# Adaptive mixing and a mixture-of-experts layer on one core: VectorE's adds go ahead of the residual, and TensorE waits once per tile

## The chip, the cores and the metric

The kernel runs on one core of a Trainium2 chip. The metric is the device time of one execution in microseconds (us). TensorE multiplies matrices into the accumulation memory PSUM, VectorE and ScalarE compute element by element, GpSimd helps in the setup, and SyncE issues the transfers between memory and the on-chip buffers. Each engine has its own queue of instructions, which it works off in order; semaphores tie the queues together.

## What is computed

`x` has the shape 128 x 32 x 512, and `cond` is 128 x 128. From `cond` come mixing weights per batch row; `x` is mixed over its 32 channels with them, and a linear layer with a routed low-rank part is added to `x`:

```
att = softmax(mlp(cond))                                # 128 x 8
y   = (att . weight) @ x + att . bias_k                 # mixes the 32 channels
g   = softmax(y @ gate_W.T); keep the best 2 of 8, normalise
h   = (y @ A) * g * 2.0                                 # 64 columns
out = x + y @ W_base.T + h @ B
```

## The kernel before

The batch is cut into 32 tiles of 128 rows (4 batch rows x 32 channels) by 512 columns. Everything about `cond` and the weights is made once at the start. Then each engine has a step per tile; the order within a step and the semaphores between the engines are written out by hand.

**TensorE**, step t: `base` for the right half of the columns and the 72 columns of gate and low-rank part (328 columns wide, 12 matmuls, "base B" below), `turn_hs` of tile t-1 (one transpose), `base` for the left half (256 columns, two of its three terms, 8 matmuls, "base A"), `lora` of tile t-1 (4 matmuls), base A's third term (4 matmuls), and `mix` of tile t+2 (4 calls, 8 matmuls in the trace). `base` has three terms, since the operands are split into a high and a low part to keep precision: high x high, high x low weights, and the low part of `y` (`y_lo`) x high. Base B of tile t writes the PSUM bank that tile t-2 used, so it has to wait until VectorE has read that bank.

**VectorE**, step t: `choose` (L436 to L446, the routing of tile t), `residual` (L450, makes `xb` = x + a per-row term), `finish` of tile t-1 (L476 and L479, two adds of a PSUM bank and `xb` into the output buffer), `scale` (L458 to L468, the low-rank part times the gate, into `hs_parts`), `ylo` of tile t+2 (L423).

**ScalarE**, step t: copies the transposed `hs` (L318), the exponential for the gate (L334), and `y_hi` of tile t+2 (L312). **SyncE**, step t: waits for `out_ready` of tile t-1 and stores its output, then waits for `mixed` and `xb_ready` of tile t and loads the tile t+4 of x into the slot (L193, L197).

The semaphores that matter here count tiles. `yhi_ready` and `ylo_ready` say that the two parts of `y` are there, `ga_done` that base B is done, `lora_done` rises by two per tile (right half, then left half), `half_ready` rises with the first add of `finish` and `out_ready` with the second. TensorE's waits `half_ready, t - 1` and `out_ready, t - 1` are for tile t-2.

Both engines write their first and last tiles out one by one and run the others in a loop of four tiles each: TensorE tiles 4 to 27, VectorE tiles 8 to 27. In the loop the values to wait for come from registers, so there register instructions stand between the others. VectorE writes its last two tiles (30 and 31) in an order of their own: `choose`, `scale`, `residual`, with all `finish` calls at the end.

Of the kernel before, what the change touches and what calls it, by code (L numbers as in the profile page):

```python
# [5 lines left out]
def adaln_moe_ffn_kernel(nc, x, cond, w0, b0, w1, b1, w2, b2, mix_w, mix_b, w_base, gate_w, lora_a, lora_b, out):  # L6
# [21 lines left out]
    GA = ER + E  # L28
# [7 lines left out]
    HALF = D // 2  # L36
    WIDE = D + GA
# [9 lines left out]
    with ctx:  # L47
# [3 lines left out]
        def sem(name):  # L51
            return ctx.enter_context(nc.semaphore(name))
# [61 lines left out]
        ps = ctx.enter_context(nc.psum_tensor("ps", [P, 8, 512], f32))  # L114
# [4 lines left out]
        YT, HT, OA, OB = 0, 2, 4, 6  # L119
# [20 lines left out]
        b_copied, bT_ps, b_hi_ready, b_lo_ready = sem("b_copied"), sem("bT_ps"), sem("b_hi_ready"), sem("b_lo_ready")  # L140
# [10 lines left out]
        yhi_ready, ylo_ready = sem("yhi_ready"), sem("ylo_ready")  # L151
        ga_done = sem("ga_done")
# [3 lines left out]
        lora_done, half_ready, out_ready = sem("lora_done"), sem("half_ready"), sem("out_ready")  # L156
# [200 lines left out]
        def _(dve):  # L357
# [62 lines left out]
            def ylo(t, k):  # L420

                dve.wait_ge(yhi_ready, t + 1)
                nc.vector.tensor_tensor(y_lo[:, k % 2], ps[:, YT + k % 2, :].rearrange("p (c n) -> p c n", c=C),  # L423
                                        y_hi[:, k % 2].bitcast(f32), ALU.subtract).then_inc(ylo_ready, 1)

            def link(ins, t, n):

                ins.then_inc(gate_step, 1)
                dve.wait_ge(gate_step, LINKS * t + n)

            def choose(t, k, bank):

                gp = k % 2
                scalar = agg_b[:, bass.ds(t, 1)]
                dve.wait_ge(ga_done, t + 1)
                link(nc.vector.scalar_tensor_tensor(  # L436
                    out=ga[:, ER:GA], in0=ga_sum[:, ER:GA], scalar=scalar,
                    in1=ps[:, bank, HALF + ER:HALF + GA], op0=ALU.mult, op1=ALU.add), t, 1)
                nc.vector.scalar_tensor_tensor(  # L439
                    out=ga[:, 0:ER], in0=ga_sum[:, 0:ER], scalar=scalar,  # L440
                    in1=ps[:, bank, HALF:HALF + ER], op0=ALU.mult, op1=ALU.add).then_inc(gate_step, 1)
                link(nc.vector.max(top8[:], ga[:, ER:GA]), t, 3)
                link(nc.vector.tensor_copy(taken[:, 0:2], top8[:, 0:2]), t, 4)
                nc.vector.tensor_scalar(gap[:, gp], ga[:, ER:GA], top8[:, 0:1], None, ALU.subtract).then_inc(gap_ready, 1)  # L444
                link(nc.vector.match_replace(rest[:], taken[:], ga[:, ER:GA + 6], LOW), t, 5)
                nc.vector.tensor_tensor(chosen[:], rest[:, 0:E], ga[:, ER:GA], ALU.not_equal).then_inc(gate_step, 1)  # L446

            def residual(t, k, turn):
                dve.wait_ge(x_in[k], 16 * turn + 16)
                nc.vector.scalar_tensor_tensor(out=xb[:, k], in0=w_sum[:], scalar=agg_b[:, bass.ds(t, 1)],  # L450
                                               in1=x_sb[:, k], op0=ALU.mult, op1=ALU.add).then_inc(xb_ready, 1)

            def scale(t, k):

                gp = k % 2
                dve.wait_ge(gate_step, LINKS * t + 6)
                dve.wait_ge(gap_exp_ready, t + 1)
                link(nc.vector.scalar_tensor_tensor(out=gate[:], in0=gap_exp[:, gp], scalar=1.0, in1=chosen[:],  # L458
                                                    op0=ALU.mult, op1=ALU.mult, accum_out=gate_total[:]), t, 7)
                link(nc.vector.reciprocal(gate_inv[:], gate_total[:]), t, 8)  # L460
                nc.vector.scalar_tensor_tensor(  # L461
                    out=hs[:].rearrange("p (e r) -> p e r", e=E), in0=ga[:, 0:ER].rearrange("p (e r) -> p e r", e=E),
                    scalar=gate_inv[:], in1=gate[:].rearrange("p (e a) -> p e a", a=1).to_broadcast([P, E, R]),
                    op0=ALU.mult, op1=ALU.mult).then_inc(hs_step, 1)
                dve.wait_ge(hs_step, 2 * t + 1)
                nc.vector.tensor_copy(hs_parts[:, gp, 0].bitcast(f32r), hs[:]).then_inc(hs_step, 1)
                dve.wait_ge(hs_step, 2 * t + 2)
                nc.vector.tensor_tensor(hs_parts[:, gp, 1], hs[:], hs_parts[:, gp, 0], ALU.subtract).then_inc(hs_ready, 1)  # L468

            def finish(t, k, turn, peeled, bank_a, bank_b):  # L470

                dve.wait_ge(lora_done, 2 * t + 1)
                dve.wait_ge(xb_ready, t + 1)
                if not peeled:
                    dve.wait_ge(stored[k], 16 * turn)
                nc.vector.tensor_tensor(o_sb[:, k, HALF:D], ps[:, bank_b, 0:HALF], xb[:, k, HALF:D],  # L476
                                        ALU.add).then_inc(half_ready, 1)
                dve.wait_ge(lora_done, 2 * t + 2)
                nc.vector.tensor_tensor(o_sb[:, k, 0:HALF], ps[:, bank_a, 0:HALF], xb[:, k, 0:HALF],  # L479
                                        ALU.add).then_inc(out_ready, 1)  # L480
# [10 lines left out]

            def step(t, k, turn, first, last, peeled):
                choose(t, k, OB + k % 2)
                residual(t, k, turn)
                if not first:
                    back = 1 if k == 0 else 0
                    b = (k - 1) % SLOTS
                    finish(t - 1, b, turn - back, peeled, OA + b % 2, OB + b % 2)
                scale(t, k)
                if not last:  # L500
                    ylo(t + 2, k)

# [22 lines left out]
        def _(pe):  # L525
# [69 lines left out]
                                            rhs, start=True, stop=True)  # L595
                last.then_inc(mixed, 1)

            def base(t, k, out, cols, terms=range(3)):

                for term in terms:  # L600
                    if term == 2:
                        pe.wait_ge(ylo_ready, t + 1)
                    y, w = (y_lo if term == 2 else y_hi), (wT_lo if term == 1 else wT_hi)
                    for c in range(C):
                        last = nc.tensor.matmul(out, y[:, k % 2, c], w[:, c, cols], start=(term == 0 and c == 0),  # L605
                                                stop=(term == 2 and c == C - 1))
                return last
# [24 lines left out]
            def sums():  # L632


                pe.wait_ge(gacol_ready, 1)
                nc.tensor.matmul(ps[:, 2, P:P + GA], ga_col[:].to_broadcast([GA, P]), ident[0:GA, 0:GA],
                                 start=True, stop=True).then_inc(gasum_ps, 1)
                pe.wait_ge(wcol_ready, C)
                pe.wait_ge(aggb_ready, SPT)
                for a in range(C):  # L640
                    last = nc.tensor.matmul(ps[:, 3, a * P:(a + 1) * P], w_col[:, a:a + 1].to_broadcast([P, P]),
                                            ident[:], start=True, stop=True)
                last.then_inc(wsum_ps, 1)

            def step(t, k, turn, first, peeled):

                if first:
                    pe.wait_ge(w_lo_ready, C)
                    pe.wait_ge(ga_lo_ready, 1)
                pe.wait_ge(yhi_ready, t + 1)  # L650
                if peeled and not first:
                    pe.wait_ge(b_lo_ready, 1)
                if not peeled:
                    pe.wait_ge(half_ready, t - 1)
                base(t, k, ps[:, OB + k % 2, 0:HALF + GA], slice(HALF, WIDE)).then_inc(ga_done, 1)
                if first:
                    sums()
                    turn_b()
                    pe.wait_ge(agg_by_act, 4 * SPT)
                    pe.wait_ge(agg_by_dve, 4 * SPT)  # L660
                else:
                    turn_hs(t - 1, (k - 1) % SLOTS)
                if not peeled:
                    pe.wait_ge(out_ready, t - 1)
                out, cols = ps[:, OA + k % 2, 0:HALF], slice(0, HALF)


                base(t, k, out, cols, range(2))
                if not first:
                    lora(t - 1, (k - 1) % SLOTS, OA + (k - 1) % 2, OB + (k - 1) % 2)  # L670
                base(t, k, out, cols, range(2, 3))
                mix(t + 2, (k + 2) % SLOTS, turn + (1 if k >= SLOTS - 2 else 0))


# [5 lines left out]
            for k in range(SLOTS):  # L680
                step(k, k, 0, k == 0, k < 2)
# [7 lines left out]
            t, k = TILES - 2, SLOTS - 2  # L689
# [39 lines left out]
```

## Time and profile before

| | us |
|---|---|
| median of 3 runs | 177.84 (177.72 to 178.73) |
| the profiled execution | 177.57 |
| its span, first to last instruction | 175.8 |
| TensorE busy (matmuls) | 165.2 |
| VectorE busy | 150.4 |
| ScalarE busy | 50.8 |
| GpSimd busy | 5.9 |

The span is what the rows of the trace cover; 1.8 us of the execution lie around it. Busy time of TensorE is an upper view of its work, since its matmuls overlap.

### The profile page before, as it was taken

How to read it: one execution, taken by the hardware profiler on the slowest of the kernel's cores; microseconds unless marked ns; L12 is line 12 of the kernel's file. 1: busy time of each engine (PE TensorE's matmuls, PEld its weight loads, DVE VectorE, ACT ScalarE, POOL GpSimd, SP SyncE). 2: the span in 40 equal slices, each digit the busy share in tenths (PEclk: the TensorE clock that was granted, in tenths of full speed). 3: DMA queues.
4: the chain of work that ended last, by engine and by line, in shares of the span. 5: the costliest groups of instructions: out<-in, count | busy, mean ns of one | idle time of the engine just before them, and what ended most of it. 6: DMA issues, size and time to landing. Idle time of an engine off the chain costs nothing.

```text
span 175.8 us, 4039 instructions
## 1 busy us (share of the span) xinstructions
PE 165.2 (94%) x1251; PEld 160.8 (91%) x1251; DVE 150.4 (86%) x615; ACT 50.8 (29%) x139; POOL 5.9 (3%) x18
## 2 busy tenths in 40 slices
PE   6978498999999999999999999999999999999991
PEld 4767498999999999999999999999999999999980
DVE  6598889888888888898888888888889988888893
ACT  3589952122222122122221222222222222212210
POOL 7211000000000000000000000000000000000000
PEclk9999999999999999999999999999999999999997
DMA  2885001334333322232233333333222222341105
GB/s 62 227 194 135 4 0 62 119 123 121 119 119 123 122 95 98 105 115 87 99 119 119 119 119 119 119 119 119 83 104 112 102 89 108 119 119 62 63 0 179
DMA packets 15001, 18.55 MB, mean 106 GB/s; under 512 B 5672, under 2 KB 6312, under 8 KB 14992
## 3 DMA queue, kind: packets, MB, share of 16 engines
q1 hardware_dynamic: 14896, 18.45, 32.2%
q8 instruction: 4, 0.07, 0.2%
q14 instruction: 5, 0.04, 0.1%
q0 software_dynamic: 96, 0.00, 0.0%
HBM read 10.05 MB, written 8.39 MB: 105 GB/s over the span
## 4 chain that ended last, share of the span: by engine, by line
PE 79%; DVE 8%; ACT 6%; DMA 2%; issue 2%; SPq 1%; DVEq 0%; ACTq 0%
PE ps L605 54%; PE ps L594 15%; PE ps L615 4%; PE ps L616 4%; ACT agg_bd L296 3%; PE ps L621 2%; DMA mix_raw<-in_L_cond_weight_dram 2%; DVE xb L450 1%; ACT w_copy L284 1%; ACT y_hi L312 1%; DVE o_sb L476 1%; SPq L173 1%; PE ps L574 1%; DVE hs L461 1%; DVE ga L439 0%
## 5 line engine op out<-in xcount | busy, mean ns | idle before, releaser
L605 PE MATMUL ps<-wT_hi,y_hi 128*128 128x328 f32 (+1 forms) x256 | 49.9, 317 | 2.4 <-ACT agg_bd L296 2.2
L605 PE MATMUL ps<-wT_hi,y_lo 128*128 128x328 f32 (+1 forms) x256 | 44.8, 297 | 0.0
L605 PE MATMUL ps<-wT_lo,y_hi 128*128 128x328 f32 (+1 forms) x256 | 44.8, 297 | 0.0
L605 PEld LDWEIGHTS ps<-wT_hi,y_hi 128*128 128x128 f32 x256 | 36.5, 189 | 3.2 <-ACT agg_bd L296 2.5
L605 PEld LDWEIGHTS ps<-wT_lo,y_hi 128*128 128x128 f32 x256 | 37.8, 188 | 0.0
L605 PEld LDWEIGHTS ps<-wT_hi,y_lo 128*128 128x128 f32 x256 | 37.7, 188 | 0.0
L594 PE MATMUL ps<-agg_bd,x_sb 128*128 (+1 forms) x256 | 33.7, 275 | 0.6 <-ACT agg_bd L296 0.6
L594 PEld LDWEIGHTS ps<-agg_bd,x_sb 128*128 128x128 f32 x256 | 31.2, 191 | 1.0 <-ACT agg_bd L296 1.0
L312 ACT ACTIVATE y_hi<-ps 128x512 fp32r<-128x512 f32 x32 | 19.1, 598 | 43.3 <-PE ps L594 43.3
L450 DVE SCALAR_TENSOR_TENSOR xb<-w_sum,agg_b,x_sb 128x512 f32<-128x512 f32 x32 | 23.9, 746 | 0.0
L423 DVE TENSOR_TENSOR y_lo<-ps,y_hi 128x512 fp32r<-128x512 f32 x32 | 21.9, 683 | 1.2 <-ACT y_hi L312 1.2
L318 ACT ACTIVATE hsT<-ps 128x128 fp32r<-128x128 f32 x32 | 8.9, 277 | 42.4 <-PE ps L621 42.4
L615 PE MATMUL ps<-bT_hi,hsT 128*128 128x256 f32 x64 | 16.7, 284 | 0.4 <-ACT hsT L318 0.4
L616 PE MATMUL ps<-bT_lo,hsT 128*128 128x256 f32 x64 | 16.5, 279 | 0.0
L334 ACT ACTIVATE gap_exp<-gap 128x8 f32<-128x8 f32 x32 | 6.7, 209 | 28.6 <-DVE gap L444 28.6
L436 DVE SCALAR_TENSOR_TENSOR ga<-ga_sum,agg_b,ps 128x8 f32<-128x8 f32 x32 | 7.1, 221 | 8.2 <-PE ps L605 8.1
L476 DVE TENSOR_TENSOR o_sb<-ps,xb 128x256 f32<-128x256 f32 x32 | 13.3, 416 | 0.0
L479 DVE TENSOR_TENSOR o_sb<-ps,xb 128x256 f32<-128x256 f32 x32 | 13.2, 413 | 0.0
L615 PEld LDWEIGHTS ps<-bT_hi,hsT 128*128 128x128 f32 x64 | 12.1, 188 | 0.7 <-ACT hsT L318 0.6
L616 PEld LDWEIGHTS ps<-bT_lo,hsT 128*128 128x128 f32 x64 | 12.0, 188 | 0.0
L461 DVE SCALAR_TENSOR_TENSOR hs<-ga,gate_inv,gate 128x64 f32<-128x64 f32 x32 | 9.1, 285 | 1.1
L439 DVE SCALAR_TENSOR_TENSOR ga<-ga_sum,agg_b,ps 128x64 f32<-128x64 f32 x32 | 9.0, 281 | 1.1
(96 smaller groups left out, 139.0 us busy)
## 6 DMA issues: line engine op xcount, KB each, us to landing
x_sb<-in_x_dram SPq DMA_DIRECT2D x32, 256.0 KB, 2.7
out_dram<-o_sb SPq DMA_DIRECT2D x31, 256.0 KB, 2.0
w_nat<-in_L_ffn_W_base_dram SPq DMA_DIRECT2D x4, 256.0 KB, 3.7
out_dram<-o_sb SPq DMA_DIRECT2D x2, 128.0 KB, 2.0
w_sb<-in_L_cond_W_dram SPq DMA_DIRECT2D x2, 64.0 KB, 2.2
mix_raw<-in_L_cond_weight_dram SPq DMA_DIRECT2D x4, 32.0 KB
ga_nat<-in_L_ffn_A_dram SPq DMA_DIRECT2D x1, 128.0 KB
b_nat<-in_L_ffn_B_dram SPq DMA_DIRECT2D x4, 32.0 KB, 4.0
```

Of the source, the lines that this page charges most:

```text
L312: nc.scalar.activation(y_hi[:, k % 2], ps[:, YT + k % 2, :].rearrange("p (c n) -> p c n", c=C), ACT.Copy).then_inc(yhi_ready, 1)
L318: nc.scalar.activation(hsT[:, k % 2], ps[:, HT, 0:P], ACT.Copy, scale=2.0).then_inc(hsT_ready, 1)
L423: nc.vector.tensor_tensor(y_lo[:, k % 2], ps[:, YT + k % 2, :].rearrange("p (c n) -> p c n", c=C), y_hi[:, k % 2].bitcast(f32), ALU.subtra ...
L439: nc.vector.scalar_tensor_tensor(out=ga[:, 0:ER], in0=ga_sum[:, 0:ER], scalar=scalar, in1=ps[:, bank, HALF:HALF + ER], op0=ALU.mult, op1=A ...
L450: nc.vector.scalar_tensor_tensor(out=xb[:, k], in0=w_sum[:], scalar=agg_b[:, bass.ds(t, 1)], in1=x_sb[:, k], op0=ALU.mult, op1=ALU.add).th ...
L461: nc.vector.scalar_tensor_tensor(out=hs[:].rearrange("p (e r) -> p e r", e=E), in0=ga[:, 0:ER].rearrange("p (e r) -> p e r", e=E), scalar= ...
L476: nc.vector.tensor_tensor(o_sb[:, k, HALF:D], ps[:, bank_b, 0:HALF], xb[:, k, HALF:D], ALU.add).then_inc(half_ready, 1)
L479: nc.vector.tensor_tensor(o_sb[:, k, 0:HALF], ps[:, bank_a, 0:HALF], xb[:, k, 0:HALF], ALU.add).then_inc(out_ready, 1)
L594: last = nc.tensor.matmul(ps[:, YT + k % 2, c * P:(c + 1) * P], x_sb[:, k, c * P:(c + 1) * P], rhs, start=True, stop=True)
L605: last = nc.tensor.matmul(out, y[:, k % 2, c], w[:, c, cols], start=(term == 0 and c == 0), stop=(term == 2 and c == C - 1))
L615: nc.tensor.matmul(out, hsT[:, k % 2], bT_hi[:, cols], start=False, stop=False, skip_group_check=True)
L616: nc.tensor.matmul(out, hsT[:, k % 2], bT_lo[:, cols], start=False, stop=True, skip_group_check=True).then_inc(lora_done, 1)
```

## The change

On VectorE, `residual` of tile t moves from between `choose` and `finish` to behind `scale`. On TensorE, base B now waits at its head for `out_ready` of tile t-2 (both adds) in place of `yhi_ready` and `half_ready`; the wait for `ylo_ready` ahead of each third term and the one for `out_ready` ahead of base A are dropped. That `y_lo` of tile t is there follows from VectorE's order: it makes it in step t-2, ahead of the adds of tile t-2 in step t-1. In the first two tiles, which have no adds to wait for, base B waits for `ylo_ready` at its head. The hand-written last two tiles stay as they were.

```diff
             def step(t, k, turn, first, last, peeled):
                 choose(t, k, OB + k % 2)
-                residual(t, k, turn)
                 if not first:
                     back = 1 if k == 0 else 0
                     b = (k - 1) % SLOTS
                     finish(t - 1, b, turn - back, peeled, OA + b % 2, OB + b % 2)
                 scale(t, k)
+                residual(t, k, turn)
                 if not last:
                     ylo(t + 2, k)
...
-            def base(t, k, out, cols, terms=range(3)):
+            def base(t, k, out, cols, terms=range(3), lo_known=False):
 
                 for term in terms:
-                    if term == 2:
+                    if term == 2 and not lo_known:
                         pe.wait_ge(ylo_ready, t + 1)
...
-                pe.wait_ge(yhi_ready, t + 1)
-                if peeled and not first:
-                    pe.wait_ge(b_lo_ready, 1)
-                if not peeled:
-                    pe.wait_ge(half_ready, t - 1)
-                base(t, k, ps[:, OB + k % 2, 0:HALF + GA], slice(HALF, WIDE)).then_inc(ga_done, 1)
+                if peeled:
+                    pe.wait_ge(ylo_ready, t + 1)
+                    if not first:
+                        pe.wait_ge(b_lo_ready, 1)
+                else:
+
+                    pe.wait_ge(out_ready, t - 1)
+                base(t, k, ps[:, OB + k % 2, 0:HALF + GA], slice(HALF, WIDE), lo_known=True).then_inc(ga_done, 1)
...
-                if not peeled:
-                    pe.wait_ge(out_ready, t - 1)
...
-                base(t, k, out, cols, range(2, 3))
+                base(t, k, out, cols, range(2, 3), lo_known=True)
```

VectorE, in a tile of its loop, from the end of `choose` to `ylo`, before (REGISTER_ALU and ISA rows are register work of the queue):

```order
L446 TENSOR_TENSOR chosen<-rest,ga 128x8 [waits gate_step]
L450 SCALAR_TENSOR_TENSOR xb<-w_sum,agg_b,x_sb 128x512 [waits x_in1]
L476 TENSOR_TENSOR o_sb<-ps,xb 128x256 [waits stored0,xb_ready,lora_done]
L479 TENSOR_TENSOR o_sb<-ps,xb 128x256 [waits lora_done]
L456 REGISTER_ALU
L458 SCALAR_TENSOR_TENSOR gate,gate_total<-gap_exp,chosen 128x8 [waits gap_exp_ready,gate_step]
```

and in the changed kernel:

```order
L446 TENSOR_TENSOR chosen<-rest,ga 128x8 [waits gate_step]
L476 TENSOR_TENSOR o_sb<-ps,xb 128x256 [waits stored0,xb_ready,lora_done]
L479 TENSOR_TENSOR o_sb<-ps,xb 128x256 [waits lora_done]
L456 REGISTER_ALU
L458 SCALAR_TENSOR_TENSOR gate,gate_total<-gap_exp,chosen 128x8 [waits gap_exp_ready,gate_step]
L429 REGISTER_ALU
L460 RECIPROCAL gate_inv<-gate_total 128x1 [waits gate_step]
L429 REGISTER_ALU
L461 SCALAR_TENSOR_TENSOR hs<-ga,gate_inv,gate 128x64 [waits gate_step]
L465 ISA
L466 CAST hs_parts<-hs 128x64 [waits hs_step]
L467 REGISTER_ALU
L468 TENSOR_TENSOR hs_parts<-hs,hs_parts 128x64 [waits hs_step]
L450 SCALAR_TENSOR_TENSOR xb<-w_sum,agg_b,x_sb 128x512 [waits x_in1]
L422 REGISTER_ALU
L423 TENSOR_TENSOR y_lo<-ps,y_hi 128x512 [waits yhi_ready]
```

The two adds now follow `choose` directly, and L450 stands between `scale` and `ylo`.

TensorE, base B, the transpose and the head of base A of a tile before:

```order
L605 MATMUL ps<-wT_hi,y_hi 128x328 [waits half_ready,yhi_ready]
L605 MATMUL ps<-wT_hi,y_hi 128x328 x3
L605 MATMUL ps<-wT_lo,y_hi 128x328 x4
L605 MATMUL ps<-wT_hi,y_lo 128x328 [waits ylo_ready]
L605 MATMUL ps<-wT_hi,y_lo 128x328 x3
L621 MATMUL ps<-ident,hs_parts 128x128 [waits hs_ready]
L605 MATMUL ps<-wT_hi,y_hi 128x256 [waits out_ready]
```

and in the changed kernel:

```order
L605 MATMUL ps<-wT_hi,y_hi 128x328 [waits out_ready]
L605 MATMUL ps<-wT_hi,y_hi 128x328 x3
L605 MATMUL ps<-wT_lo,y_hi 128x328 x4
L605 MATMUL ps<-wT_hi,y_lo 128x328 x4
L621 MATMUL ps<-ident,hs_parts 128x128 [waits hs_ready]
L605 MATMUL ps<-wT_hi,y_hi 128x256 x4
```

The matmuls are the same and in the same order; only what stands in the brackets has moved.

## Rows read from the trace of the kernel before

**Rows 1.** The page: busy time of each engine, share of the span, instructions
```profile
PE 165.2 (94%) x1251; PEld 160.8 (91%) x1251; DVE 150.4 (86%) x615; ACT 50.8 (29%) x139; POOL 5.9 (3%) x18
```
**Rows 2.** Chain of work: start us, us; base B of tiles 2, 4, 8, 9, 30
```profile
30.15 1.95 PE ps L605 x12
...
39.69 1.80 PE ps L605 x12
...
58.50 1.80 PE ps L605 x12
...
63.21 1.88 PE ps L605 x12
...
162.77 1.82 PE ps L605 x12
```
**Rows 3.** Timeline around base B of tile 4 (start us, us, engine)
```profile
38.52 0.97 PEld L594 LDWEIGHTS ps<-agg_bd,x_sb 128*128 128x128 f32 x8
...
38.84 0.42 DVE L476 TENSOR_TENSOR o_sb<-ps,xb 128x256 f32<-128x256 f32 x1
...
39.42 0.61 PEld L605 LDWEIGHTS ps<-wT_hi,y_hi 128*128 128x128 f32 x4
...
39.99 0.63 PEld L605 LDWEIGHTS ps<-wT_lo,y_hi 128*128 128x128 f32 x4
...
40.59 0.63 PEld L605 LDWEIGHTS ps<-wT_hi,y_lo 128*128 128x128 f32 x4
...
41.18 0.14 PEld L621 LDWEIGHTS ps<-ident,hs_parts 128*128 128x128 f32 x1
...
41.53 0.22 DVE L436 SCALAR_TENSOR_TENSOR ga<-ga_sum,agg_b,ps 128x8 f32<-128x8 f32 x1 [0.25 <-PE ps L605]
```
**Rows 4.** Timeline of VectorE's step 16 and the head of base B 17
```profile
97.93 0.14 PEld L621 LDWEIGHTS ps<-ident,hs_parts 128*128 128x128 f32 x1
...
98.37 0.22 DVE L436 SCALAR_TENSOR_TENSOR ga<-ga_sum,agg_b,ps 128x8 f32<-128x8 f32 x1 [0.26 <-PE ps L605]
...
99.25 0.28 PE L616 MATMUL ps<-bT_lo,hsT 128*128 128x256 f32 x1
...
99.74 0.75 DVE L450 SCALAR_TENSOR_TENSOR xb<-w_sum,agg_b,x_sb 128x512 f32<-128x512 f32 x1
99.97 0.98 PEld L594 LDWEIGHTS ps<-agg_bd,x_sb 128*128 128x128 f32 x8
...
100.41 0.42 DVE L476 TENSOR_TENSOR o_sb<-ps,xb 128x256 f32<-128x256 f32 x1
100.75 0.41 DVE L479 TENSOR_TENSOR o_sb<-ps,xb 128x256 f32<-128x256 f32 x1
100.94 0.19 PEld L605 LDWEIGHTS ps<-wT_hi,y_hi 128*128 128x128 f32 x1
```
**Rows 5.** Timeline of tile 30, where scale follows choose directly
```profile
165.86 0.17 DVE L446 TENSOR_TENSOR chosen<-rest,ga 128x8 f32<-128x8 f32 x1
166.07 0.17 DVE L458 SCALAR_TENSOR_TENSOR gate<-gap_exp,chosen 128x8 f32<-128x8 f32 x1
```
**Rows 6.** Timeline of tiles 0 and 1 on VectorE, and base B of tile 2
```profile
25.06 0.17 DVE L446 TENSOR_TENSOR chosen<-rest,ga 128x8 f32<-128x8 f32 x1
...
25.81 0.16 DVE L458 SCALAR_TENSOR_TENSOR gate<-gap_exp,chosen 128x8 f32<-128x8 f32 x1
...
27.50 0.21 DVE L436 SCALAR_TENSOR_TENSOR ga<-ga_sum,agg_b,ps 128x8 f32<-128x8 f32 x1
...
30.03 0.60 PEld L605 LDWEIGHTS ps<-wT_hi,y_hi 128*128 128x128 f32 x4
```
**Rows 7.** Timeline of the setup's end: y_lo of tile 0, base A of tile 0
```profile
15.95 0.69 DVE L423 TENSOR_TENSOR y_lo<-ps,y_hi 128x512 fp32r<-128x512 f32 x1
...
21.88 0.54 PEld L605 LDWEIGHTS ps<-wT_hi,y_hi 128*128 128x128 f32 x4 [2.47 <-ACT agg_bd L296]
```
**Rows 8.** The page: loads of x, KB each, median us from issue to landing
```profile
x_sb<-in_x_dram SPq DMA_DIRECT2D x32, 256.0 KB, 2.7
```

## The prediction, made before the changed kernel ran

> **What bounds the kernel now.** I read the page's busy times first, then the chain of work, then the timeline of single tiles. TensorE is busy 94% of the span and VectorE 86% [rows 1], so either could set the pace; the chain decides. From tile 2 to tile 30 it runs through TensorE alone, one tile after the other. What to see in it is that the same 12 matmuls of base B take 1.80 us in one tile and up to 1.88 in another [rows 2]. Between tiles 4 and 8 the period is (58.50 - 39.69) / 4 = 4.70 us, with every base B at 1.80; between tiles 8 and 30 it is (162.77 - 58.50) / 22 = 4.74. The matmuls are the same, so about 0.04 us per tile is stall.
>
> The timeline shows where. `mix` loads its weights eight times; the row's 0.98 less one load of 0.19 makes seven steps of 0.112, so the load of base B could come 8 x 0.112 = 0.90 after the first. In tile 4 that is 38.52 + 0.90 = 39.42, and it does start at 39.42; the add that it waits for (L476, `half_ready`) had ended at 39.26, 0.16 earlier [rows 3]. In tile 17 it could start at 99.97 + 0.90 = 100.87 and starts at 100.94; there L476 ends at 100.83, 0.11 earlier [rows 4]. So a load starts no sooner than 0.11 to 0.12 after the add's end, and in this tile the add is late. Why late: VectorE's `choose` starts 0.35 after the transpose's load in tile 4 (41.18 to 41.53) and 0.44 after it in tile 16 (97.93 to 98.37) [rows 3, 4]. The first is written out, the second is in VectorE's loop, whose `choose` has a register instruction holding the wait on `ga_done`. This 0.09 uses up the 0.05 of margin. The stall begins at tile 9 (1.88 [rows 2]), the first base B behind a VectorE step of the loop; TensorE's own loop began at tile 4 without one, so its register instructions are not the cause.
>
> **The change part by part.**
>
> *The residual behind scale.* L450 holds VectorE for 100.41 - 99.74 = 0.67 between `choose` and the adds [rows 4]. Without it the first add of step 16 can start at 99.74 and end at 100.16, the second at 99.74 + 0.34 = 100.08, ending at 100.49. Does `lora` allow that? The first of its two halves ends at 99.25 + 0.28 = 99.53, the second two matmuls (0.24) later at 99.77: both ahead of the adds that read them, by 0.21 and 0.31 [rows 4]. No new wait there. Behind the adds, `scale` is 0.67 earlier too, and `ylo` where it was, since L450 has only changed its place ahead of it. VectorE's work per tile stays the same, and it idles 0.26 per tile waiting for base B [rows 4], so it has room. The exponential that `scale` needs comes from ScalarE; the adds still lie between `choose` and `scale` and take 0.67, and in tile 30, with nothing between, `scale` starts 0.21 after L446 without a wait [rows 5].
>
> *Both adds ahead of base B.* TensorE now waits for the end of the second add: 100.49 + 0.12 = 100.61, against 100.87 at which it is free. The margin is 0.26 where it was -0.07 with the old order and the old wait. So the stall of the loop goes: from tile 8 to tile 30, 104.27 - 22 x 4.70 = 0.87 us. Next late is nothing: the loads then follow each other at 4.70 per tile, which is TensorE's own pace.
>
> *The waits that are dropped.* Four of the waits of a TensorE step go (one of the two at base B's head, one at base A's head, two for `y_lo`). In tile 4 the four loads of the second term, which has no wait, take 40.59 - 39.99 = 0.60; the four of the third, which waits for `ylo_ready` at its head, take 41.18 - 40.59 = 0.59 [rows 3]. A wait that is long met costs 0 to 0.01, so I take 0, and keep 4 x 0.01 x 29 = 1.2 us as the far end. None of them hid anything: `y_lo` and the adds were early.
>
> By the Trainium skill, page "TensorE: Matmul & The Clock Gate", section "Back-to-back issue gap", a matmul of N columns alone takes N / 2.4 + about 2.5 ns; 328 columns would be 139 ns and base B 1.67 us, not the 1.80 of the row. Were the waits what keeps it from that, dropping them would give 0.13 x 29 = 3.8 us more. The trace does not agree: the term without a wait runs at the same 150 ns per matmul as the one with it.
>
> *The start.* In step 0 there are no adds, and `scale` now follows `choose`. There L446 to L458 took 0.75 [rows 6]; with nothing between it is 0.21 in tile 30 [rows 5]. So `hs` of tile 0, for which TensorE waits, comes 0.54 earlier. But VectorE then has the same work up to `choose` of tile 1, and 0.12 more: L450 used to start 0.75 - 0.67 = 0.08 after L446, and `scale` starts 0.21 after it. `choose` of tile 1 starts at 27.50 + 0.12 = 27.62. With the offsets of [rows 4] (1.37 to the first add's place, 0.34 to the second, 0.41 long) the second add ends at 29.74, and base B of tile 2 loads at 29.86 where it was 30.03 [rows 6]. Gain 0.17 here, not 0.54: VectorE is what is late in this tile. The offset of 1.37 is that of the first tile of a loop turn; if it is 1.34 the gain is 0.20. I take 0.2, ends 0 and 0.54.
>
> *Base B of tile 0* now waits for `y_lo`, which ends at 15.95 + 0.69 = 16.64, some 0.6 later than it started [rows 7]. Behind it TensorE idles 2.47 us for ScalarE's copies ahead of base A [rows 7]; that covers it. Without the cover it would be 0.6 once.
>
> *The x loads.* SyncE issues the load of tile t+4 after `xb_ready`, so behind L450, and ahead of it stands the store of tile t-1, which waits for the second add. Before, the load of step 16 could go when that add had ended, at 101.16; L450 was long done. Now the store can go at 100.49 and the load waits for L450. From `scale`'s start at about 100.42 that is at most 1.69 (25.81 to 27.50, which is `scale` and `ylo` [rows 6]) and L450's own 0.75 later, 102.9. With 2.7 to landing [rows 8] x of tile 20 is there by 105.6, and `mix` reads it in step 18, two periods after the 99.97 of this one, at 109.4. Nearly four us cover it; cost nothing. Were that cover gone, each us of lateness would be a us per tile.
>
> *The end.* The last two tiles keep their order, and all of it hangs on base B of tile 30, so it moves as a block.
>
> Sum: 0.87 + 0.20 + 0 = 1.07 us. The span goes from 175.8 to 174.7 and the profiled execution from 177.57 to 176.5. The median is 0.27 above the profiled execution, so 177.84 becomes 176.8.
>
> **The rivals.**
>
> *The dropped waits were not free* (faster). Against it stand the 0.60 and 0.59 above; for it only that 0.01 is below what the rows resolve. At the far end 1.07 + 1.2 gives 175.6; chance 0.07. If more than the rows' 0.01 were hidden, say 0.13 per tile, 176.8 - 3.8 gives 173.0; chance 0.01. The latter is what the skill's rule above would give, and the trace speaks against it as said there.
>
> *The stall comes back under another name* (no change). The new wait stands alone at base B's head, and its value comes from a register in the loop. If handling that costs 0.04 to 0.05 per tile, as the register instruction did on VectorE (0.09), the 0.87 are spent again, and if the start gives nothing the time stays at 177.7. For it: in both engines' loops registers cost something somewhere. Against it: TensorE's loop of tiles 4 to 8 had two such waits and no stall.
>
> *The adds become the bound* (slower). TensorE now waits for the second add where it waited for the first, 0.34 earlier. If the adds could not move up, because `lora_done` reaches VectorE later than I reckon, base B would start 0.34 later in each of the 20 tiles behind a step of the loop and 0.34 - 0.05 later in the other 8: 6.8 + 2.3 = 9 us, 186.9 us. It decides from the point where the second add ends over 0.26 later than 100.49, that is where `lora`'s last matmul is seen 0.31 + 0.26 = 0.57 after its end. Against it: base B of tile 4 ends at 39.69 + 1.80 = 41.49 and `choose` answers at 41.53, 0.04 later [rows 2, 3]; in the loop it is 0.09 more.
>
> **How the numbers follow.** A measurement of this kernel tells about 1% from no change, here 1.8 us. The forecast (176.4 to 177.2) has a chance of 0.70, the returned stall (177.4 to 178.0) 0.15, the costly waits (173.0 to 176.2) 0.08 together, the adds as bound 0.07. A range of 176.1 to 177.7 holds the first and most of the second. Faster by over 1%, below 176.06, has 0.09; slower by over 1% has 0.06; within 1% 0.85.
>
> **What would show it right or wrong.** In the changed kernel's chain every base B from tile 3 on takes 1.80 and the period is 4.70 from tile 3 to 30; the first load of base B follows `mix` by 0.112 in the loop; L479 ends some 0.38 ahead of it. Base B of tile 2 loads at about 29.85, its wait ended by L479. If base B's pieces stay at 1.84, the register wait was the cause; if the period falls below 4.70, the waits had a price; if L476 starts late behind L446 with an idle put down to TensorE, `lora` holds the adds. I would be wrong altogether if the adds ran slower while TensorE writes PSUM beside them: they would need to take 0.67 instead of 0.41.

## The result, and the profile after

The changed kernel takes 176.76 us (median of 14 executions, 176.34 to 177.43), the kernel before 178.14 beside it (14 executions, 177.37 to 178.74). The ratio is 0.9931, with a 95% interval of 0.9912 to 0.9950: 0.9 to 1.6 us faster. The profiled execution of the changed kernel took 176.76 us, its span 174.9. The forecast was a gain of 1.07 us and a time of 176.8. The medians lie 1.38 apart, since the kernel before ran at 178.14 here and not at the 177.84 that the forecast started from.

The page of the changed kernel, first part (columns as in [rows 1]):

```profile
PE 164.1 (94%) x1251; PEld 159.4 (91%) x1251; DVE 151.5 (87%) x615; ACT 50.8 (29%) x139; POOL 5.9 (3%) x18
```

The same instructions, and TensorE is busy for 1.1 us less. The chain of work of the changed kernel (start us, us), base B of tiles 2, 3, 8, 9 and 30, answers to [rows 2]:

```profile
29.97 2.06 PE ps L605 x12
...
34.94 1.80 PE ps L605 x12
...
58.45 1.80 PE ps L605 x12
...
63.16 1.81 PE ps L605 x12
...
161.92 1.81 PE ps L605 x12
```

Base B of tile 9 is at 1.81 where it was 1.88, and all 28 pieces from tile 3 on are at 1.79 to 1.81. From tile 9 to tile 30 the period is (161.92 - 63.16) / 21 = 4.70 against 4.74 before.

The timeline of VectorE's step 16 in the changed kernel (start us, us, engine) answers to [rows 4]:

```profile
97.57 0.14 PEld L621 LDWEIGHTS ps<-ident,hs_parts 128*128 128x128 f32 x1
...
98.02 0.22 DVE L436 SCALAR_TENSOR_TENSOR ga<-ga_sum,agg_b,ps 128x8 f32<-128x8 f32 x1 [0.23 <-PE ps L605]
...
98.90 0.28 PE L616 MATMUL ps<-bT_lo,hsT 128*128 128x256 f32 x1
...
99.57 0.42 DVE L476 TENSOR_TENSOR o_sb<-ps,xb 128x256 f32<-128x256 f32 x1
99.61 0.98 PEld L594 LDWEIGHTS ps<-agg_bd,x_sb 128*128 128x128 f32 x8
...
99.91 0.41 DVE L479 TENSOR_TENSOR o_sb<-ps,xb 128x256 f32<-128x256 f32 x1
...
100.51 0.60 PEld L605 LDWEIGHTS ps<-wT_hi,y_hi 128*128 128x128 f32 x4
```

`choose` still starts 0.45 behind the transpose's load; the late answer in VectorE's loop is still there. But the second add now ends at 100.32, and base B loads at 99.61 + 0.90 = 100.51, the moment TensorE is free. The load waits for nothing.

The start of the work, in the kernel before (its `choose` of tile 0, timeline):

```profile
23.80 0.22 DVE L436 SCALAR_TENSOR_TENSOR ga<-ga_sum,agg_b,ps 128x8 f32<-128x8 f32 x1
```

and in the changed kernel, up to base B of tile 2:

```profile
24.01 0.22 DVE L436 SCALAR_TENSOR_TENSOR ga<-ga_sum,agg_b,ps 128x8 f32<-128x8 f32 x1
...
26.71 0.14 PEld L621 LDWEIGHTS ps<-ident,hs_parts 128*128 128x128 f32 x1 [0.50 <-DVE hs_parts L468]
...
29.17 0.42 DVE L476 TENSOR_TENSOR o_sb<-ps,xb 128x256 f32<-128x256 f32 x1
29.50 0.41 DVE L479 TENSOR_TENSOR o_sb<-ps,xb 128x256 f32<-128x256 f32 x1
...
29.97 0.59 PEld L605 LDWEIGHTS ps<-wT_hi,y_hi 128*128 128x128 f32 x4 [0.32 <-DVE o_sb L479]
```

Base B of tile 2 came 30.03 - 23.80 = 6.23 after `choose` of tile 0 [rows 6] and now comes 5.96 after it: 0.27 gained. It waits for the second add, as the idle time behind its row says.

So the two profiled executions add up as follows, each stretch from the first load of base B: tile 3 to tile 30 takes 126.98 instead of 127.77, -0.79; `choose` 0 to base B 2, -0.27; the setup ahead of `choose` 0 came 0.22 later (24.01 against 23.80), which is scatter (23.83 in the second profiled execution of the changed kernel); the rest +0.03. Together -0.82, the difference of the spans.

### The profile page after: what moved, and what is told of

It reads as the page before. It is cut to its first block, busy times and chain, and to the rows that moved or that the text cites. A ratio compares the mean times of both kernels' runs of the same rounds, so it can differ in the third digit from the quotient of the medians.

```text
span 174.9 us, 4017 instructions
## 1 busy us (share of the span) xinstructions
PE 164.1 (94%) x1251; PEld 159.4 (91%) x1251; DVE 151.5 (87%) x615; ACT 50.8 (29%) x139; POOL 5.9 (3%) x18
## 4 chain that ended last, share of the span: by engine, by line
PE 78%; DVE 10%; ACT 6%; DMA 2%; SPq 2%; issue 1%; DVEq 0%; ACTq 0%
PE ps L605 53%; PE ps L594 14%; PE ps L615 4%; PE ps L616 4%; ACT agg_bd L296 3%; DMA mix_raw<-in_L_cond_weight_dram 2%; PE ps L621 2%; DVE xb L450 1%; DVE y_lo L423 1%; ACT w_copy L284 1%; DVE ga L439 1%; ACT y_hi L312 1%; DVE o_sb L479 1%; DVE o_sb L476 1%; SPq L173 1%
## 5 line engine op out<-in xcount | busy, mean ns | idle before, releaser
L450 DVE SCALAR_TENSOR_TENSOR xb<-w_sum,agg_b,x_sb 128x512 f32<-128x512 f32 x32 | 23.8, 745 | 0.0
L476 DVE TENSOR_TENSOR o_sb<-ps,xb 128x256 f32<-128x256 f32 x32 | 13.5, 423 | 0.6
```

## The experiments

The times scatter by 1 to 1.6 us from one execution to the next, and part of that is the setup: `choose` of tile 0 starts between 23.75 and 24.87 in the profiled executions below. So beside the time of each kernel stand two stretches of its trace that are free of that: from `choose` of tile 0 to the first load of base B 2, and from base B 3 to base B 30. All are in us. The kernel before ran beside each group, at 177.80, 178.19 and 177.97.

| kernel | time | ratio to before (95%) | choose 0 to B 2 | B 3 to B 30 |
|---|---|---|---|---|
| before | 178.14 | 1 | 6.23 | 127.77 |
| changed | 176.76 | 0.9931 (0.9912 to 0.9950) | 5.96 | 126.98 |
| changed, again | 176.58 | 0.9936 (0.9912 to 0.9959) | 5.97 | 126.97 |
| 1 VectorE's order alone | 177.02 | 0.9946 (0.9923 to 0.9970) | 5.70 | 126.98 |
| 2 TensorE's waits alone | 185.05 | 1.0392 (1.0369 to 1.0414) | 6.51 | 134.64 |
| 3 first add at the head | 176.30 | 0.9914 (0.9887 to 0.9941) | 5.63 | 126.97 |
| 3 again | 176.32 | 0.9920 (0.9891 to 0.9950) | 5.63 | 127.00 |
| 4 before, VectorE's loop written out | 177.46 | 0.9961 (0.9946 to 0.9977) | 6.69 | 126.72 |
| 5 480 met waits more | 176.69 | 0.9942 (0.9921 to 0.9964) | 5.97 | 127.02 |
| 6 idle add on VectorE | 177.15 | 0.9950 (0.9932 to 0.9969) | 6.30 | 126.97 |
| 7 as 3, VectorE's loop written out | 176.38 | 0.9899 (0.9882 to 0.9917) | 5.64 | 126.98 |
| 8 before, one wait less at the head | 176.96 | 0.9947 (0.9928 to 0.9966) | 6.18 | 127.09 |
| 9 as 2, a met wait more at the head | 186.31 | 1.0464 (1.0426 to 1.0502) | 6.57 | 135.99 |

**The yardstick.** The changed kernel once more.

> The changed kernel again, as the yardstick for the other three of this group. Expected 1.0 to 1.4 us below the kernel before (0.992 to 0.994 of it), with every base B from tile 3 on at 1.80 in the chain.

It came out as expected, at 0.9936.

**1. VectorE's order alone.** TensorE as before:

```diff
                 choose(t, k, OB + k % 2)
-                residual(t, k, turn)
...
                 scale(t, k)
+                residual(t, k, turn)
```

> VectorE's new order alone; TensorE keeps all its old waits. Theory (the gain comes from the earlier adds, the dropped waits cost nothing): all of the gain and 0.2 to 0.3 us more than the changed kernel, since base B of tile 2 waits only for the first add, which in the changed kernel's trace ends at 29.59 against 29.91 for the second; every later base B at 1.80, period 4.70. Rival (the dropped waits had a price of 0.01 each or more): slower than the changed kernel by 1 us or more.

The loop's stall is gone with this alone, 126.98, and `choose` 0 to base B 2 is 0.26 shorter than in the changed kernel. The median of the time, 177.02, does not show the 0.26; its profiled execution had `choose` 0 at 24.61, 0.6 later than the changed kernel's, and the intervals overlap. The stretches decide: the rival that the dropped waits had a price is out where they are met and nothing waits beside them.

**2. TensorE's waits alone.** The changed kernel with `residual` put back between `choose` and `finish`.

> TensorE's new waits alone, VectorE's old order: base B waits for the second add, which still stands behind the residual. Theory (the adds' end sets base B's load, 0.12 after it): the period is 5.09 in the loop (1.77 of base B, 0.45 to choose, 2.76 to the second add's end, 0.12) and 4.99 outside, against 4.70 as TensorE's own pace: 7 to 10 us slower than the kernel before, 185 to 188 us. Rival (the wait is met anyway or the dropped waits pay for it): within 1 us of before.

Slower by 3.9%, 6.9 us. The direction is that of the theory, the size is under it: the period is 5.02 in the loop and 4.91 outside, not 5.09 and 4.99. Timeline of this kernel, the second add and the load that waits for it:

```profile
99.46 0.41 DVE L479 TENSOR_TENSOR o_sb<-ps,xb 128x256 f32<-128x256 f32 x1
...
99.93 0.45 PEld L605 LDWEIGHTS ps<-wT_hi,y_hi 128*128 128x128 f32 x3 [0.24 <-DVE o_sb L479]
```

The add ends at 99.87 and the load starts at 99.93: 0.05 behind it (0.053 in all 28 tiles that wait), where [rows 4] had 0.11 to 0.12. This gave the question of experiments 8 and 9.

The trace of the kernel before already held the answer. Base B of tile 16 is the first of a turn of TensorE's loop, and its timeline there reads:

```profile
95.68 0.41 DVE L476 TENSOR_TENSOR o_sb<-ps,xb 128x256 f32<-128x256 f32 x1
...
96.16 0.60 PEld L605 LDWEIGHTS ps<-wT_hi,y_hi 128*128 128x128 f32 x4
```

The add is as late as in the other tiles of the loop, ending at 96.09, but the load starts 0.07 behind it, at the moment TensorE is free, and base B 12, 16, 20 and 24 have no stall. So "no sooner than 0.11 to 0.12" in the prediction held only for the other tiles.

**3. The first add at the head.** The changed kernel with the head's wait split again, and `yhi_ready` still dropped:

```diff
                 else:
-                    pe.wait_ge(out_ready, t - 1)
+                    pe.wait_ge(half_ready, t - 1)
                 base(t, k, ps[:, OB + k % 2, 0:HALF + GA], slice(HALF, WIDE), lo_known=True).then_inc(ga_done, 1)
...
+                if not peeled:
+                    pe.wait_ge(out_ready, t - 1)
                 out, cols = ps[:, OA + k % 2, 0:HALF], slice(0, HALF)
```

> The changed kernel with base B waiting for half_ready (the first add) at its head and base A for out_ready at its head, as before the change; the waits for y_lo and y_hi stay dropped. Theory: equal to the kernel with VectorE's new order alone within 0.2 us, 0.2 to 0.3 us faster than the changed kernel, all of it at base B of tile 2. Rival (the three waits that differ have a price): 0.5 to 1 us faster than VectorE's order alone.

and the second time

> The version with VectorE's new order and base B behind the first add once more, as the candidate for the fastest: 0.990 to 0.992 of the kernel before, 0.2 to 0.3 us below the changed kernel.

176.30 and 176.32, 0.3 to 0.5 below the changed kernel (176.76 and 176.58), and 0.33 of it stands in the stretch to base B 2 (5.63 against 5.96). Timeline of the second run: the first add of tile 0 and the load of base B 2.

```profile
28.98 0.42 DVE L476 TENSOR_TENSOR o_sb<-ps,xb 128x256 f32<-128x256 f32 x1
29.32 0.41 DVE L479 TENSOR_TENSOR o_sb<-ps,xb 128x256 f32<-128x256 f32 x1
29.46 0.59 PEld L605 LDWEIGHTS ps<-wT_hi,y_hi 128*128 128x128 f32 x4
```

The load starts 0.05 behind the first add's end at 29.40, with the second add still under way. In experiment 1, whose head holds two waits, the same pair reads:

```profile
29.77 0.42 DVE L476 TENSOR_TENSOR o_sb<-ps,xb 128x256 f32<-128x256 f32 x1
...
30.31 0.45 PEld L605 LDWEIGHTS ps<-wT_hi,y_hi 128*128 128x128 f32 x3
```

The add ends at 30.19 and the load starts at 30.31, 0.12 behind it. That is the 0.07 between 5.70 and 5.63. Waiting once per tile costs 0.33 us here, once; of all versions that were run, those with VectorE's new order and the first add alone at the head are the fastest, by their stretches more surely than by their medians, whose intervals overlap with the changed kernel's.

**4. The kernel before, with VectorE's loop written out.**

```diff
-            with dve.Fori(2, GROUPS - 1) as g:
+            for g in range(2, GROUPS - 1):
```

> The kernel before with VectorE's loop over tiles 8 to 27 written out and nothing else changed, so that its waits are against constants. Theory (the loop's register instruction on the wait of choose costs 0.09 and makes the first add late): choose follows the transpose's load by 0.35 in all tiles, every base B from tile 3 on at 1.80, 0.9 us faster than before (0.995). Rival (the stall has another cause that sets in at 60 us, a transfer or memory): base B stays at 1.84 on average and the time is that of before.

0.9961, 0.7 us faster, and no stall in any tile. Timeline:

```profile
98.11 0.14 PEld L621 LDWEIGHTS ps<-ident,hs_parts 128*128 128x128 f32 x1
...
98.46 0.22 DVE L436 SCALAR_TENSOR_TENSOR ga<-ga_sum,agg_b,ps 128x8 f32<-128x8 f32 x1 [0.25 <-PE ps L605]
...
100.47 0.42 DVE L476 TENSOR_TENSOR o_sb<-ps,xb 128x256 f32<-128x256 f32 x1
...
101.04 0.45 PEld L605 LDWEIGHTS ps<-wT_hi,y_hi 128*128 128x128 f32 x3
```

`choose` follows the transpose's load by 0.35 here, in what was the loop with 0.44 [rows 4], and the first add ends 0.15 ahead of the load. So the loop's way of holding the wait of `choose` is what made the add late. One row of the kernel before's trace (listed by source line: count, shortest/median/longest duration in ns, first and last start) shows it, in the 20 tiles of VectorE's loop:

```profile
L436 DVEq FUSED_REGOPS  x20: 46/46/46, 60.3 to 150.5; - x20
```

This register instruction of the queue holds the wait on `ga_done`, and it is absent in experiment 4. The stretch to base B 2 was longer in this execution, for another reason, told at the end. From base B 3 to 30 it is 0.25 shorter than in the changed kernel, 4.693 a tile against 4.703; why, stays open. Against the kernel before, this stretch is 1.05 shorter, 0.8 of it the stall, and the start 0.46 longer; the medians give 0.7.

**5. More met waits.** The changed kernel with a wait for `ylo_ready` on each matmul of base B and of the third term.

> The changed kernel with a wait for ylo_ready, long met, on each of the 16 matmuls of base B and of base A's third term in every tile from 0 to 29: 480 waits more. Theory (a met wait costs nothing, since TensorE is bound by its own matmuls): within 0.3 us of the changed kernel. Rival (0.01 us each): 4.8 us slower.

0.9942 against 0.9936. The chain of this kernel, base B of tiles 3 and 30, each matmul with a wait:

```profile
34.76 1.81 PE ps L607 x12
...
161.78 1.82 PE ps L607 x12
```

127.02 against 126.97 in the stretch, 0.05 us for some 430 waits. A met wait on a matmul costs nothing that can be measured here.

**6. An idle add on VectorE.** One more instruction between `choose` and the adds:

```diff
                 if not first:
+                    nc.vector.tensor_tensor(junk[:], w_sum[:, 0:HALF], w_sum[:, HALF:D], ALU.add)
                     back = 1 if k == 0 else 0
```

> The changed kernel with one idle add of VectorE (128x256, operands and output that nobody else uses), about 0.33 us, between choose and the adds, in every tile from 1 to 29. Theory (base B loads 0.12 after the second add's end; the margin that is left is 0.07 at the first tile of each turn of VectorE's loop, 0.25 at the others of the loop, 0.34 outside): stalls of 0.26 and 0.08 in the loop and none outside: 5 x 0.26 + 15 x 0.08 + 0.33 at tile 2 = 2.8 us slower than the changed kernel. Rival (the margin is wider): no difference; rival (VectorE has become the bound): 0.33 in each tile, 9 us.

It cost 0.34 at base B 2 (6.30 against 5.96) and nothing after it (126.97). The expectation of 2.8 us fell, and so did the rival of 0.33 in each tile; the rival "the margin is wider" held from base B 3 on. Timeline of its step 20:

```profile
119.03 0.41 DVE L480 TENSOR_TENSOR o_sb<-ps,xb 128x256 f32<-128x256 f32 x1
...
119.50 0.45 PEld L607 LDWEIGHTS ps<-wT_hi,y_hi 128*128 128x128 f32 x3
```

The second add (L480 in this kernel) ends 0.06 ahead of the load: right at the edge of 0.05, in nearly every tile of the loop. VectorE no longer idles for base B, and its page row reads:

```profile
PE 164.6 (94%) x1251; PEld 160.0 (91%) x1251; DVE 157.8 (90%) x644; ACT 50.8 (29%) x139; POOL 5.9 (3%) x18
```

The list of waits shows VectorE idle for base B no more (4.7 us in 20 tiles in the changed kernel). I had put the load 0.12 behind the add, not 0.05, which alone is the 0.08 expected in most tiles; and at the first tile of a turn the idle add runs while the register instructions are worked off, so it takes their place there instead of adding to them: the first add starts 0.42 behind L446 in every tile of the loop here, where the changed kernel has 0.29 at the first tile of a turn and 0.11 at the others.

**7. As 3, with VectorE's loop written out too.**

> VectorE's new order, base B behind the first add, and VectorE's loop written out. Theory: TensorE is at its own pace of 4.70 already, so writing out the loop brings nothing more: 1.2 to 1.6 us faster than before, as without it. Rival (register work in VectorE's loop costs something besides the late adds): 0.5 us or more faster than that.

126.98 and 5.64, the same stretches as in 3, and 176.38 against 176.30 and 176.32. With the adds early the loop's register work costs nothing that can be seen. The kernel before was at 178.19 beside this group, so the median came 1.8 us below it, over the 1.2 to 1.6 expected; the stretches show no gain over experiment 3.

**8. The kernel before with one wait less.** Base B's head waits for `half_ready` alone in tiles 2 to 29:

```diff
-                pe.wait_ge(yhi_ready, t + 1)
+                if peeled:
+                    pe.wait_ge(yhi_ready, t + 1)
```

> The kernel before with one wait less: base B's head waits for half_ready alone in tiles 2 to 29, no longer for yhi_ready too (y_hi is there when the first add of two tiles back is). VectorE's order and all other waits as before. Theory (new: a matmul that waits for two semaphores starts 0.06 us later behind the last of them than one that waits for one; 0.116 was read before the change and 0.053 behind a single wait): base B loads 0.05 after the first add's end and the loop's stall of 0.05 is all but gone, base B at 1.80 to 1.82, 0.8 to 1.0 us faster than before. Rival (the 0.12 is the wait as such, and only earlier adds remove the stall): base B stays at 1.84 and the time is that of before.

0.9947: 1.0 us faster, with VectorE untouched. Base B 3 to 30 takes 127.09, 0.68 less than before. The chain, base B of tiles 9 and 10, and behind it the timeline of step 17:

```profile
63.22 1.83 PE ps L605 x12
...
67.95 1.79 PE ps L605 x12
```

```profile
104.43 0.98 PEld L594 LDWEIGHTS ps<-agg_bd,x_sb 128*128 128x128 f32 x8
...
104.85 0.42 DVE L476 TENSOR_TENSOR o_sb<-ps,xb 128x256 f32<-128x256 f32 x1
...
105.33 0.45 PEld L605 LDWEIGHTS ps<-wT_hi,y_hi 128*128 128x128 f32 x3
```

The first add is as late as it was, ending at 105.27, and the load starts at 105.33, where TensorE is free (104.43 + 0.90). What is left is 0.01 to 0.03 at the first tile of each of VectorE's loop turns.

**9. One met wait more on a head that stalls.** Experiment 2 with `yhi_ready`, long met, beside `out_ready`:

```diff
                 else:
+                    pe.wait_ge(yhi_ready, t + 1)
                     pe.wait_ge(out_ready, t - 1)
```

> TensorE's new waits with VectorE's old order, as in the 185 us run, with yhi_ready added again to base B's head beside out_ready. The added wait is long met. Theory (two semaphores on one matmul cost 0.06 behind the last of them): the load comes 0.116 after the second add's end in the tiles where one matmul holds both waits (all but the first of each of TensorE's loop turns, 22 of 28), 0.053 in the others, and the kernel is 1.4 us slower than with the single wait, 186.4. Rival (a met wait is free): 185.0 as without it.

186.31 against 185.05 (expected 186.4 and 185.0). Timeline:

```profile
105.55 0.41 DVE L479 TENSOR_TENSOR o_sb<-ps,xb 128x256 f32<-128x256 f32 x1
...
106.08 0.59 PEld L605 LDWEIGHTS ps<-wT_hi,y_hi 128*128 128x128 f32 x4 [0.33 <-issue]
```

The add ends at 105.96 and the load starts 0.12 behind it. In the first tile of each turn of TensorE's loop, where a register instruction holds the `yhi_ready` wait and the matmul only the other, it is 0.05; base B of tile 16:

```profile
100.50 0.41 DVE L479 TENSOR_TENSOR o_sb<-ps,xb 128x256 f32<-128x256 f32 x1
...
100.97 0.30 PEld L605 LDWEIGHTS ps<-wT_hi,y_hi 128*128 128x128 f32 x2 [0.24 <-DVE o_sb L479]
```

The stretch of 27 tiles grew by 1.35 us.

What the second wait turns into stands in the trace, here in the kernel before (a like row, x22, stands at L656 in this experiment, and none at the head in experiments 2, 3 and 8):

```profile
L654 PEldq EVENT_SEMAPHORE  x22: 51/51/51, 30.0 to 157.7; - x22
```

In 22 of the 28 tiles an instruction of TensorE's queue stands ahead of the load. It holds the wait for the late semaphore (`half_ready`, here `out_ready`), while the load itself holds the met one (`yhi_ready`). It starts 0.04 behind the add's end, takes 0.05, and the load follows 0.025 later: together the 0.116. In the other 6 tiles of this experiment the load holds the late wait, and the time is 0.053 to 0.055. So what counts is which instruction holds the late semaphore, and not the number of waits as such. Writing the two waits in the other order, so that the load holds the late one, was not tried.

## Why the prediction was right

**The bound** was read rightly: TensorE alone, with a stall of about 0.04 per tile between `mix` and base B. It went, and the period is 4.70 as forecast.

**The term of the loop's stall** was put at 0.87 from tile 8 to tile 30 and measured 0.80 over the same tiles (0.79 over tiles 3 to 30). The 0.07 between them is TensorE's own pace, taken as 4.70 and measured as 4.703, times 22. That the loop's register instruction makes `choose`, and with it the add, late is shown by writing out the loop (experiments 4 and 7). It is half of the cause. The other half I passed over: the row's 0.12 between the add's end and the load is not the wait as such, but a late wait held by a queue instruction of its own, ahead of a load that holds the met one. Held by the load it is 0.05 (experiments 2, 3, 8 and 9), and then the late add is just in time. The change brought both cures, the earlier add and the single wait, and each alone takes the stall away (126.98 in experiment 1, 127.09 in 8). The two gains do not add: there is one stall, and it can be taken away once.

**The step that failed**, in the part on the dropped waits, is "A wait that is long met costs 0 to 0.01, so I take 0". For the waits in the middle of a run of matmuls it holds, and more firmly than I could say (0.05 us for some 430). For the one at base B's head, `yhi_ready` beside a semaphore that comes late, it does not: the met one adds 0.06 to the answer to the late one. Since the other part of the change had already removed that stall, the sum came out right without it.

**The sum** was 1.07, and the two stretches of the traces together give 1.06. That close a match is partly luck: the loop's term was 0.07 too large and the start's 0.07 too small. So is the match of 176.8 with the median 176.76, since the medians lie 1.38 apart and the traces 1.06. The interval of 0.9 to 1.6 us is what the medians can tell.

**The margin** of the second add was forecast as 0.26 and is 0.13 to 0.31, over the 0.05 of a single wait. In step 16 the add ends only 0.19 ahead of the load, since the first add starts 1.55 behind `choose` and not 1.37. `lora` is not the reason, its first half being done at 99.18. It is the first step of a turn of VectorE's loop, and its order has register instructions in front of that add, one of them with the add's waits; behind the residual they cost 0.03 (L446 to L476 took 0.78 there and 0.75 in the other steps), and now 0.18. In most other tiles of the loop the add ends 0.36 ahead, and there the forecast of 0.38 was right. The prediction had worked with step 16 as if it were any step. The adds themselves took 0.41 to 0.42, as before.

**The start** was put at 0.2 with ends of 0 and 0.54, and measured 0.27: the 0.12 of later `choose` came true, the first add started 1.33 behind it and not 1.37, and the load answered 0.05 behind its single wait, not 0.12. That VectorE and not TensorE is late there was right, and experiment 3 shows what the later of the two adds costs there, 0.33.

**Base B of tile 0** started later, as forecast, and ScalarE's copies covered it. **The x loads** were in time everywhere; no load of base B or `mix` waited for one.

**The rivals.** The adds as bound came true only where VectorE's order was left alone: 6.9 us against 9 in the prediction, which had taken 0.12 for the answer behind the add in 28 tiles where it is 0.05. TensorE's part of the change is a loss without VectorE's. The returned stall did not come.

## What to carry to other kernels

When an engine stalls by hundredths at one place in each tile, look at both sides of the wait: what makes the event late, and which instruction holds the wait for it, the one that works or one ahead of it in the queue. If the order of another engine already implies a semaphore, take it off where another one comes late; taking it off where every wait is long met brings nothing. And wait for the earliest event that suffices: one wait for the later of two adds was free in the steady tiles and cost 0.33 us at the start, and 7 us when the adds were not moved up first.

## What the runs showed of the hardware

A weight load behind a single semaphore started 0.053 us after the end of the VectorE instruction that raised it, in 28 tiles of experiment 2; behind two semaphores, the late one held by a queue instruction ahead of the load (0.051 us long) and the long met one by the load, 0.116 us, in the kernel before and in experiment 9.

An instruction of VectorE whose wait is held by a register instruction of the loop answered base B's end 0.10 later than one with a constant (0.45 against 0.35 behind the transpose's load, experiments 3 and 7). It is the same pattern: an instruction of the queue, 0.046 us long, holds the wait ahead of the one that works.

TensorE's granted clock is not the same in each execution. In experiment 4's profiled execution it fell in the middle of the start. The columns of this view are the stretch, its length, the busy time and count of five engines, the clock, the DMA share and GB/s:

```profile
20.00:22.00 2.00, 0.00 (x0) 0.00 (x0) 1.38 (x3) 1.92 (x4) 0.00 (x0) 1.00 0.00 0
22.00:24.00 2.00, 1.95 (x13) 1.96 (x14) 1.35 (x3) 1.70 (x4) 0.00 (x0) 0.76 0.00 0
24.00:26.00 2.00, 2.00 (x11) 2.00 (x11) 1.86 (x10) 0.29 (x2) 0.00 (x0) 0.50 0.00 0
26.00:30.00 4.00, 4.00 (x31) 3.99 (x31) 3.40 (x17) 1.01 (x3) 0.00 (x0) 0.94 0.26 68
```

TensorE had idled for 2.47 us before 22.0, and from 24 to 26 the clock was at 0.50, the lower of its two levels (1.2 of 2.4 GHz): 11 matmuls where the kernel before did 17. That goes with the 6.69 in the table, 0.46 more than in the kernel before, whose instructions are the same up to there. The kernel before idled for the same 2.47 us [rows 7] and kept its clock at 1.00 in its profiled execution. The changed kernel idles 1.79 us there, because base B of tile 0 starts later. Whether this makes the fall rarer was not tried.
